# The bias of the exponentials formed from six columns, written as three spaced pairs, in an attention kernel with text and image keys

## The chip, the cores and the metric

One NeuronCore of one Trainium2 chip runs the kernel. The metric is device time of one execution in microseconds; the number given for a kernel is the median over its runs. Engines are PE (TensorE), DVE (VectorE), ACT (ScalarE), POOL (GpSimd) and SP (SyncE, which issues the DMAs). L760 is line 760 of the kernel's source.

## The reference

`x` is 2 x 2048 x 640, the context 2 x 154 x 1024, of which the last four tokens are image tokens; there are 20 heads of 32 columns, and 150 text tokens. All products are cut to what is computed:

```python
q = heads(x @ W_q); k_t, v_t = heads(text @ W_k), heads(text @ W_v)
probs_t = softmax(q k_t^T * attn_scale)                    # over 150 text tokens
text_out = probs_t v_t
qsem = l2norm(probs_t @ text); sem = qsem @ l2norm(ip)^T   # 4 image tokens
probs_ip = softmax(q k_ip^T * attn_scale + 0.5 * sem) * mask
out = (text_out + probs_ip v_ip) @ W_out + b_out + x
```

## The kernel before

A first stage (to about 116 us) loads the weights and the context, splits the weights into a high and a low f16 part, and builds tables of keys, values and context products, so that attention runs without the context itself. Then 32 tiles of 128 rows of `x` follow, 16 for each batch. Most of them run in loops over pairs of tiles; the first and the last pair of each batch are written out.

A tile has five groups `g` of four heads; `i` counts the groups of all tiles, and `par` alternates between two buffers. Each engine has its own program in a fixed order, and they meet in semaphores. For group `i` the steps are:

- PE forms the scores of four heads in two PSUM banks (`group_scores`, L1197), 154 columns a head.
- DVE reduces each head's 150 text scores to their maximum (`maxima`, L925) into `s_max`, waits for its own end, and multiplies by the row's factor `row_c` and by -1 into `s_bias`: this is the bias product, an instruction of the helper `ts` (L760). `par` picks one of two sets of four columns.
- ACT copies the four image scores of each head (L603), then takes four exponentials (`exps`, L709) with `scale=row_c` and one column of `s_bias` as bias, into `e`.
- PE transposes `e` (L1256). ACT copies the transpose as the high f16 part, DVE subtracts for the low part (`e_low`, L764). POOL splits the first 22 tokens' columns (`split_rest`, L501, L502, L505).
- PE multiplies by the tables (`main_product`, L1240, L1247); DVE multiplies by `e` and sums (`group_dots`, L941); ACT copies the results to `stats`.

PE's order in group `g` is: scores of group `i + 1` (they wait for the exponentials of group `i`), the transposes of group `i`, the main product of group `i - 1`. Into this the work of other tiles is woven. At `g == 0` PE transposes the finished rows of tile `n - 2` (L1209, L1210) and ACT copies them as the high part (`out_high`, L603). At `g == 1` DVE forms the low part right behind that group's bias product (`out_low`, L1002), and PE's output product (L1221, L1223) waits for it. At `g == 2` and `g == 3` DVE adds the residual (L1012). The tail of tile `n - 1` (norms, image softmax, L956 to L995) runs on DVE at `g == 1` and `g == 4`.

POOL's other work in a tile, in its own order: after the split of `g == 1` the residual input plus the output bias (`residual`, L490, 640 columns); after that of `g == 2` the row norms and the scaled rows of tile `n + 2` (`unit_rows`, L434, L439, L444, 640 columns) and the text output of tile `n - 1` (`text_part`, L484); after those of `g == 3` and `g == 4` a power (`norm_inverse`, L476).

All tiles of the loop lie in one SBUF tensor, `area`, cut into parts one behind the other; so most names in the profile are `area` and `ps` (PSUM).

Of the kernel before, what the change touches and what calls it, by code (L numbers as in the profile page):

```python
# [30 lines left out]
ACT = mybir.ActivationFunctionType  # L31
# [3 lines left out]
P = 128  # L35
# [9 lines left out]
def repeated(ap, axis, n):  # L45

    shape = list(ap.shape)
    shape[axis] = n
    return ap.broadcast_to(shape)


def xattn_program(nc, x, ctx, mask, w_q, w_k, w_v, w_k_ip, w_v_ip, w_out, b_out, out):
# [8 lines left out]
    HG = P // D  # L61
# [22 lines left out]
    with ExitStack() as stack:  # L84
        def sb(name, shape, dt=F32):
            return stack.enter_context(nc.sbuf_tensor(name, shape, dt))

        def sem(name):
            return stack.enter_context(nc.semaphore(name))
# [21 lines left out]
        x_sq, x_sqg, x_rn, row_n, row_c, row_ip = (  # L111
            sb(n, [P, 2]) for n in ("x_sq", "x_sqg", "x_rn", "row_n", "row_c", "row_ip"))
# [9 lines left out]
        def part(rows, *dims, dt=F32):  # L122
            n = 1
            for d in dims:
                n *= d
            words = n if dt == F32 else (n + 1) // 2
            view = area[0:rows, cut[0]:cut[0] + words]
            cut[0] += words
            assert cut[0] <= AREA
            if dt != F32:  # L130
                view = view.bitcast(dt)
            if len(dims) == 1:
                return view
            names = "abcd"[:len(dims)]
            return view.rearrange(f"p ({' '.join(names)}) -> p {' '.join(names)}",
                                  **dict(zip(names[1:], dims[1:])))
# [29 lines left out]
        e = part(P, NG, HG, T)  # L166
# [6 lines left out]
        oT = part(P, 2, CC + 1, P, dt=F16)  # L173
        x_res = part(P, 2, C)
        y = part(P, 2, C)
        s_max = part(P, 2, HG)
        s_bias = part(P, 2, HG)
        ege = part(P, 2, HEADS)
        ip_score = part(P, 2, HEADS, NIP)
        ip_kept = part(P, HEADS, NIP)  # L180
# [25 lines left out]
        def N(k):  # L206
# [24 lines left out]
        scores, max_ready, bias_ready, e_ready, rest_scaled, rest_hi, rest_lo = (  # L231
            sem(n) for n in ("scores", "max_ready", "bias_ready", "e_ready", "rest_scaled", "rest_hi",
                             "rest_lo"))
# [69 lines left out]
        def tiles(eng):  # L303

            for lo, hi, b in SEGMENTS:
                if hi - lo == 1:
                    for u in range(2):
                        yield lo * 2 + u, u, b, lo == b * PPB
                else:
                    with eng.Fori(lo, hi) as pair:  # L310
                        for u in range(2):
                            yield pair * 2 + u, u, b, False

        def known(n):
            return isinstance(n, int)
# [285 lines left out]
        def _(act):  # L601
            def copy(o, i, scale=1.0):
                return nc.scalar.activation(o, i, ACT.Copy, scale=scale)  # L603
# [16 lines left out]
            def q_high(n, u, bank):  # L620
                act.wait_ge(q_psum[bank], n + 1)
                if not before(n, 1):

                    act.wait_ge(ld_qs[1 - u], (n + u) * 128)
                copy(q_hl[:, HI, Q_COLS[bank]], ps_m[:, Q_COLS[bank]], Q_DOWN).then_inc(q_hi[bank], 1)
# [6 lines left out]
            for k in range(len(jobs)):  # L632
# [9 lines left out]
                if k == job_at("wv")[0]:  # L642
# [4 lines left out]
                    for hl in range(2):  # L647
                        for b in range(B):
                            for h in range(2):
                                r = slice(64 * h + 32 * b, 64 * h + 32 * b + TR)  # L650
                                vr = v_rest[r, hl, :].rearrange("p (n h d) -> p n h d", h=2, d=D)
                                for q in range(4):
                                    rows = slice(32 * q, 32 * q + TR)
                                    pairs = slice(h * NPR // 2, (h + 1) * NPR // 2)
                                    last = copy(t_rest[rows, hl, b, pairs, q % 2, 0:D], vr[:, :, q % 2, :])
# [42 lines left out]
            def exps(i, par, g, u, queries_of=None):  # L698

                act.wait_ge(max_ready, i + 1)  # L700
                src = ps[:, BANK_B:BANK_B + 2, 0:2 * TA].rearrange("p b (h t) -> p b h t", h=2)
                copy(ip_score[:, u, g * HG:(g + 1) * HG, :].rearrange("p (b h) n -> p b h n", b=2),
                     src[:, :, :, T:TA], row_ip[:, u:u + 1]).then_inc(ip_ready, 1)
                act.wait_ge(bias_ready, i + 1)
                if not (known(i) and i < NG):
                    act.wait_ge(dots, i - NG + 1)
                for j in range(HG):
                    src = ps[:, BANK_B + j // 2, (j % 2) * TA:(j % 2) * TA + T]
                    last = nc.scalar.activation(e[:, g, j, :], src, ACT.Exp, bias=s_bias[:, par, j:j + 1],  # L709
                                                scale=row_c[:, u:u + 1])  # L710
                    if j == 0 and queries_of:
                        q_high(*queries_of, 1)
                last.then_inc(e_ready, 1)
# [5 lines left out]
            def out_high(n):  # L719
                act.wait_ge(oT_psum, n + 1)  # L720
                if not before(n, 1):
                    act.wait_ge(y_psum, 2 * n)
                copy(oT[:, HI], ps_m[:, 0:C + P].rearrange("p (c s) -> p c s", c=CC + 1)
                     ).then_inc(oT_hi, 1)

            exps(0, 0, 0, 0)
            for n, u, _b, _f in tiles(act):
                for g in range(NG):
                    i = n * NG + g
                    par = (u * NG + g) % 2  # L730
                    if g == 0 and not before(n, 1) and not (known(n) and n + 1 >= NT):
                        q_high(n + 1, 1 - u, 0)
                    if g == 4 and loads_ahead(n):
                        x_high(n + 2)
                    e_high(i, par)
                    if not (known(i) and i == NT * NG - 1):
                        beside = g == 0 and not before(n, 1) and not (known(n) and n + 1 >= NT)
                        exps(i + 1, 1 - par, (g + 1) % NG, u if g < NG - 1 else 1 - u,
                             (n + 1, 1 - u) if beside else None)
                    copy_rest(i, par)  # L740
                    if not (known(i) and i < 1):
                        copy_stats(i - 1, (g - 1) % NG, u if g >= 1 else 1 - u)
                    if g == 0 and not before(n, 2):
                        out_high(n - 2)
                    if g == 1 and loads_ahead(n):
                        row_squares(n + 2, u)
                    if g == (3 if known(n) and n + 1 >= NT else 4) and not before(n, 1):
                        exp_ip(n - 1)
# [7 lines left out]
        def _(dve):  # L756
            def ts(o, i, s1, s2=None, op0=ALU.mult, op1=None):
                if s2 is None:
                    return nc.vector.tensor_scalar(o, i, s1, None, op0)
                return nc.vector.tensor_scalar(o, i, s1, s2, op0, op1 or ALU.mult)  # L760
# [8 lines left out]
            def link(ins):  # L769

                links[0] += 1
                ins.then_inc(fac_link, 1)
                dve.wait_ge(fac_link, links[0])
# [101 lines left out]
            for k in range(len(jobs)):  # L875
# [18 lines left out]
                if kind == "mask":  # L894
# [6 lines left out]
                    for hl in range(2):  # L901
                        for b in range(B):
                            last = nc.vector.tensor_copy(t_main[:, hl, b, :, D:W],
                                                         repeated(g_nat[:, hl, b:b + 1, 0:W - D], 1, HEADS))
                            for q in range(4):
                                rows, r = slice(32 * q, 32 * q + TR), slice(32 * b, 32 * b + TR)
                                last = nc.vector.tensor_copy(
                                    t_rest[rows, hl, b, :, q % 2, D:WR],
                                    repeated(g_rest[r, hl:hl + 1, 0:WR - D], 1, NPR))
# [11 lines left out]
            def maxima(i, par, g, u):  # L921

                dve.wait_ge(scores, i + 1)
                src = ps[:, BANK_B:BANK_B + 2, 0:2 * TA].rearrange("p b (h t) -> p b h t", h=2)
                nc.vector.tensor_reduce(s_max[:, par, :].rearrange("p (b h) -> p b h", b=2),  # L925
                                        src[:, :, :, 0:T], axis=AX_X, op=ALU.max).then_inc(max_ready, 1)
                dve.wait_ge(max_ready, i + 1)

                ts(s_bias[:, par, :], s_max[:, par, :], row_c[:, u:u + 1], -1.0).then_inc(bias_ready, 1)

            def e_low(i, par):
                dve.wait_ge(eT_hi, i + 1)
# [82 lines left out]

            dve.wait_ge(pip_zero, 1)
            dve.wait_ge(rowc_ready, 4)
            maxima(0, 0, 0, 0)
            for n, u, b, _f in tiles(dve):
                for g in range(NG):  # L1020
                    i = n * NG + g
                    par = (u * NG + g) % 2
                    if not (known(i) and i == NT * NG - 1):
                        if g == NG - 1:
                            dve.wait_ge(rowc_ready, 2 * n + 4)
                        maxima(i + 1, 1 - par, (g + 1) % NG, u if g < NG - 1 else 1 - u)
# [337 lines left out]
```

## Time and profile before

| | |
|---|---|
| median of 3 runs | 891.6 us (890.7 to 892.49) |
| span of the profiled execution | 890.8 us |
| PE busy | 773.2 us, 87% |
| DVE busy | 756.5 us, 85% |
| ACT busy | 585.0 us, 66% |
| POOL busy | 474.6 us, 53% |

The span runs from the first to the last instruction of one profiled execution; no other time of that execution is given, and the median of the runs lies 0.8 us above its span. Matmuls are pipelined and their ends are modelled, so a busy PE is not PE at its peak. The idle time before an instruction is put down to the instruction that released it.

### The profile page before, as it was taken

What the parts mean: (1) busy time and instruction counts of PE and PEld (TensorE: products, weight loads), DVE (VectorE), ACT (ScalarE), POOL (GpSimd) and SP (SyncE); (2) the same over time, 40 slices, a digit from 0 to 9 for tenths busy, and PEclk for the clock granted to TensorE, in tenths of its full rate; (3) what the DMA queues carried; (4) which work ended last, traced back from release to release, by engine and by line L of the source; (5) the groups of instructions that cost most, each with busy time, mean ns of one, the idle gap of its engine ahead of it and who ended that gap; (6) DMA issues with size and microseconds to landing.
All of it is one profiled execution on the core that took longest, in us unless ns stands there. A gap on an engine that the chain in (4) does not pass through costs nothing.

```text
span 890.8 us, 25667 instructions
## 1 busy us (share of the span) xinstructions
PE 773.2 (87%) x8509; PEld 656.0 (74%) x8509; DVE 756.5 (85%) x2583; ACT 585.0 (66%) x1593; POOL 474.6 (53%) x734
## 2 busy tenths in 40 slices
PE   5996747899999999999999999999999999999785
PEld 3664547787877788878888887778787877788663
DVE  5538957999999999999999999999999999999872
ACT  1122858677777777777777777777777777777640
POOL 1211035565656666656666666656565656666552
PEclk9997969999999999999999999999999999999987
DMA  8473121222222222222222222222222222222100
GB/s 326 163 187 119 31 75 31 61 76 73 71 69 71 70 70 70 70 70 74 74 76 75 76 75 75 61 59 60 72 74 72 71 69 71 70 70 56 54 31 30
DMA packets 49892, 70.10 MB, mean 79 GB/s; under 512 B 15320, under 2 KB 31720, under 8 KB 49840
## 3 DMA queue, kind: packets, MB, share of 16 engines
q1 hardware_dynamic: 49840, 69.45, 26.2%
q8 instruction: 28, 0.46, 0.2%
q14 instruction: 24, 0.20, 0.1%
HBM read 36.41 MB, written 10.49 MB: 53 GB/s over the span
## 4 chain that ended last, share of the span: by engine, by line
PE 57%; DVE 17%; ACT 6%; issue 5%; SPq 1%; DMA 0%; POOL 0%; DVEq 0%; ACTq 0%; POOLq 0%
PE ps L1185 14%; PE ps L1221 11%; PE ps L1240 11%; DVE area L760 6%; PE ps L1197 6%; DVE area L925 6%; ACT area L709 5%; PE ps L1256 4%; DVE area L1002 3%; PE ps L1209 2%; PE ps L1247 2%; PE ps L1223 2%; PE ps L1173 2%; PE ps L1263 1%; SPq L378 1%
## 5 line engine op out<-in xcount | busy, mean ns | idle before, releaser
L603 ACT ACTIVATE area<-ps 128x512 f16<-128x512 f32 (+7 forms) x624 | 273.6, 462 | 149.3 <-PE ps L1256 45.0
L709 ACT ACTIVATE area<-ps,area,row_c 128x150 f32<-128x150 f32 x640 | 256.3, 484 | 49.5 <-DVE area L760 47.6
L1240 PE MATMUL ps<-t_main,area 128*128 128x187 f16 x1920 | 202.5, 246 | 3.5 <-ACT area L603 2.8
L1221 PE MATMUL ps<-wo_hl,area 128*128 128x320 f16 x960 | 163.8, 305 | 44.8 <-DVE area L1002 44.8
L501 POOL TENSOR_TENSOR area<-area,p_up 128x128 f32<-128x128 f32 x160 | 63.9, 400 | 248.4 <-ACT area L709 237.4
L1240 PEld LDWEIGHTS ps<-t_main,area 128*128 128x128 f16 x1920 | 156.5, 98 | 17.4 <-issue 11.4
L941 DVE CUSTOM_DVE_ANT_0 area<-ps,area 128x150 f32<-128x150 f32 x640 | 160.7, 305 | 9.3 <-PE ps L1247 9.2
L925 DVE TENSOR_REDUCE area<-ps 128x4 f32<-128x600 f32 x160 | 125.1, 782 | 45.9 <-PE ps L1197 38.8
L764 DVE SCALAR_TENSOR_TENSOR area<-ps,area 128x512 f16<-128x512 f32 (+2 forms) x256 | 158.4, 649 | 2.1 <-ACT area L603 1.5
L1221 PEld LDWEIGHTS ps<-wo_hl,area 128*128 128x128 f16 x960 | 91.6, 99 | 82.6 <-DVE area L1002 50.3
L1185 PE MATMUL ps<-area,wq_hl 128*128 128x128 f16 x2400 | 146.1, 220 | 3.2 <-DVE area L764 3.2
L1185 PEld LDWEIGHTS ps<-area,wq_hl 128*128 128x128 f16 x2400 | 138.4, 99 | 7.9 <-issue 3.9
L476 POOL TENSOR_TENSOR area<-area,minus_half 128x10 f32<-128x10 f32 x64 | 125.1, 1955 | 8.0 <-DVE area L962 8.0
L760 DVE TENSOR_SCALAR area<-area,row_c 128x4 f32<-128x4 f32 x160 | 99.3, 621 | 5.7
L1197 PE MATMUL ps<-k_tab,area 128*128 128x154 f16 x640 | 69.4, 231 | 33.8 <-ACT area L709 19.4
L1256 PE MATMUL ps<-ident,area 128*128 128x128 f32 x640 | 96.8, 274 | 0.5 <-issue 0.5
L1197 PEld LDWEIGHTS ps<-k_tab,area 128*128 128x128 f16 x640 | 47.1, 97 | 53.6 <-issue 50.9
L1247 PE MATMUL ps<-t_rest,area 128*128 128x118 f16 x640 | 86.3, 217 | 0.0
L505 POOL TENSOR_TENSOR area<-area 128x128 f16<-128x128 f32 x160 | 68.5, 428 | 22.9
L1256 PEld LDWEIGHTS ps<-ident,area 128*128 128x128 f32 x640 | 68.7, 142 | 0.6 <-issue 0.6
L502 POOL TENSOR_TENSOR area<-area,p_up 128x128 f16<-128x128 f32 x160 | 63.9, 399 | 0.0
L1223 PE MATMUL ps<-wv_hl,area 128*128 128x320 f16 x192 | 58.3, 303 | 0.0
(110 smaller groups left out, 962.6 us busy)
## 6 DMA issues: line engine op xcount, KB each, us to landing
area<-area SPq DMA_DIRECT2D x512, 40.0 KB, 1.9
x_in<-in_x SPq DMA_DIRECT2D x32, 320.0 KB, 3.0
area<-in_x SPq DMA_DIRECT2D x32, 320.0 KB, 3.3
out<-area SPq DMA_DIRECT2D x32, 320.0 KB, 2.3
area<-in_L_xattn_W_k SPq DMA_DIRECT2D x2, 1280.0 KB, 10.3
area<-in_L_xattn_W_v SPq DMA_DIRECT2D x1, 2560.0 KB, 17.8
area<-in_L_xattn_W_k_ip SPq DMA_DIRECT2D x1, 2560.0 KB, 10.6
area<-in_L_xattn_W_v_ip SPq DMA_DIRECT2D x1, 2560.0 KB, 9.9
```

Source lines behind the costliest of these rows:

```text
L476: nc.gpsimd.tensor_tensor(n_inv[:, heads], n_sq[:, heads], minus_half[:, heads], ALU.pow).then_inc(ninv_ready, 1)
L603: return nc.scalar.activation(o, i, ACT.Copy, scale=scale)
L709: last = nc.scalar.activation(e[:, g, j, :], src, ACT.Exp, bias=s_bias[:, par, j:j + 1], scale=row_c[:, u:u + 1])
L760: return nc.vector.tensor_scalar(o, i, s1, s2, op0, op1 or ALU.mult)
L764: return nc.vector.scalar_tensor_tensor(out=o, in0=i, scalar=f, in1=high, op0=ALU.mult, op1=ALU.subtract)
L925: nc.vector.tensor_reduce(s_max[:, par, :].rearrange("p (b h) -> p b h", b=2), src[:, :, :, 0:T], axis=AX_X, op=ALU.max).then_inc(max_read ...
L941: last = nc.vector.tensor_tensor_reduce(out=e[:, g, j, :], in0=ps[:, BANK_N + j // 2, lo:lo + T], in1=e[:, g, j, :], scale=1.0, scalar=0.0 ...
L1185: last = nc.tensor.matmul(ps_m[:, k * P:(k + 1) * P], wq_hl[:, w_part, c, k * P:(k + 1) * P], xT[:, x_part, c, :], start=(first and k in ( ...
L1197: last = nc.tensor.matmul(ps[:, BANK_B + j // 2, (j % 2) * TA:(j % 2 + 1) * TA], q_stack[:, u, j, g * P:(g + 1) * P], k_tab[:, j, b, g, :] ...
L1221: nc.tensor.matmul(dst, oT[:, o_part, c, :], wo_hl[:, w_part, c, cols], start=((o_part, w_part) == PASSES[0] and c == 0), stop=False)
L1240: nc.tensor.matmul(ps[:, BANK_N + pr, hh * W:(hh + 1) * W], eT[:, par, e_part, j * P:(j + 1) * P], t_main[:, t_part, b, g * HG + j, :], st ...
L1256: last = nc.tensor.transpose(ps[:, BANK_T, j * P:(j + 1) * P], e[:, g, j, TR:T], ident[:])
```

## The change

`s_max` gets six columns for each `par` in place of four. The reduction still writes the first four; the two others are set to zero once, ahead of the first `maxima`. The bias product reads all six and writes them to `s_bias` as three pairs, each four columns apart. The exponentials take their columns from the first two pairs. The parts of `area` behind `s_bias` move by 20 columns of 4 bytes.

```diff
-        s_max = part(P, 2, HG)
-        s_bias = part(P, 2, HG)
+        s_max = part(P, 2, HG + 2)
+        s_bias = part(P, 2, HG // 2 + 1, HG)
...
-                    last = nc.scalar.activation(e[:, g, j, :], src, ACT.Exp, bias=s_bias[:, par, j:j + 1],
+                    last = nc.scalar.activation(e[:, g, j, :], src, ACT.Exp, bias=s_bias[:, par, j // 2, j % 2:j % 2 + 1],
                                                 scale=row_c[:, u:u + 1])
...
-                nc.vector.tensor_reduce(s_max[:, par, :].rearrange("p (b h) -> p b h", b=2),
+                nc.vector.tensor_reduce(s_max[:, par, 0:HG].rearrange("p (b h) -> p b h", b=2),
                                         src[:, :, :, 0:T], axis=AX_X, op=ALU.max).then_inc(max_ready, 1)
                 dve.wait_ge(max_ready, i + 1)
 
-                ts(s_bias[:, par, :], s_max[:, par, :], row_c[:, u:u + 1], -1.0).then_inc(bias_ready, 1)
+
+                ts(s_bias[:, par, :, 0:2], s_max[:, par, :].rearrange("p (b h) -> p b h", h=2),
+                   row_c[:, u:u + 1], -1.0).then_inc(bias_ready, 1)
...
             dve.wait_ge(rowc_ready, 4)
+            link(nc.vector.memset(s_max, 0.0))
             maxima(0, 0, 0, 0)
```

Here `HG` is 4 and `link` waits for the instruction's own end.

## Rows read from the trace of the kernel before

**Rows 1.** The page's first line: the span and the instructions in it.

```profile
span 890.8 us, 25667 instructions
```

**Rows 2.** Busy us and (instructions) of each engine in three stretches; PE clock, DMA.

```profile
166.80:822.00 655.20, 601.58 (x7057) 525.38 (x7056) 602.85 (x2156) 482.51 (x1317) 405.23 (x617) 1.00 0.24 70
```

**Rows 3.** Waits from 166.8 to 822.0: who waited for whom, us, times, longest.

```profile
PE ps L1221 <- DVE area L1002: 40.0, 28, 1.4
...
PE ps L1197 <- ACT area L709: 9.4, 28, 0.4
```

**Rows 4.** Groups by line and form, DVE: busy us, mean ns, idle before.

```profile
L760 DVE TENSOR_SCALAR area<-area,row_c 128x4 f32<-128x4 f32 x160 | 99.3, 621 | 5.7
```

**Rows 5.** Line L760: duration in ns, min/median/max, first and last start.

```profile
L760 DVE TENSOR_SCALAR area<-area,row_c x160: 229/230/1504, 116.8 to 853.9; 128x4 f32<-128x4 f32 x160
L760 DVE TENSOR_SCALAR area<-area,mask_sb x32: 235/236/239, 162.0 to 875.4; 128x20 f32<-128x20 f32 x32
```

**Rows 6.** DVE in order of time, one tile: start us, us, instruction [idle before].

```profile
407.00 0.78 DVE L925 TENSOR_REDUCE area<-ps 128x4 f32<-128x600 f32 x1 [0.56 <-PE ps L1197]
...
407.82 1.19 DVE L760 TENSOR_SCALAR area<-area,row_c 128x4 f32<-128x4 f32 x1
...
412.05 0.23 DVE L760 TENSOR_SCALAR area<-area,row_c 128x4 f32<-128x4 f32 x1
412.29 0.69 DVE L764 SCALAR_TENSOR_TENSOR area<-ps,area 128x512 f16<-128x512 f32 x1
...
424.22 0.78 DVE L925 TENSOR_REDUCE area<-ps 128x4 f32<-128x600 f32 x1
425.04 1.50 DVE L760 TENSOR_SCALAR area<-area,row_c 128x4 f32<-128x4 f32 x1
426.45 0.94 DVE L1002 TENSOR_TENSOR area<-ps,area 128x768 f16<-128x768 f32 x1
```

**Rows 7.** POOL in order of time, the same tile.

```profile
407.73 1.25 POOL L444 TENSOR_TENSOR area<-x_in,x_rn 128x640 f32<-128x640 f32 x1 [0.16 <-POOL x_rn L439]
...
411.98 1.96 POOL L476 TENSOR_TENSOR area<-area,minus_half 128x10 f32<-128x10 f32 x1
...
424.97 1.53 POOL L490 TENSOR_TENSOR area<-area,bias_sb 128x640 f32<-128x640 f32 x1
```

**Rows 8.** DVE in order of time, in a tail near the end.

```profile
857.21 0.24 DVE L979 TENSOR_REDUCE area<-area 128x20 f32<-128x80 f32 x1
857.48 1.57 DVE L981 TENSOR_TENSOR area<-area 128x80 f32<-128x80 f32 x1
```

**Rows 9.** POOL in order of time, the same stretch.

```profile
856.95 0.52 POOL L505 TENSOR_TENSOR area<-area 128x128 f16<-128x128 f32 x1
857.43 1.53 POOL L490 TENSOR_TENSOR area<-area,bias_sb 128x640 f32<-128x640 f32 x1
```

**Rows 10.** PE in order of time, the same tile as rows 6.

```profile
410.76 0.43 PE L1197 MATMUL ps<-k_tab,area 128*128 128x154 f16 x4 [0.42 <-ACT area L709]
...
414.28 0.43 PE L1197 MATMUL ps<-k_tab,area 128*128 128x154 f16 x4
...
425.74 0.28 PE L1263 MATMUL ps<-ident,area 128*128 128x128 f16 x2
...
427.45 0.72 PE L1221 MATMUL ps<-wo_hl,area 128*128 128x320 f16 x4 [1.44 <-DVE area L1002]
```

**Rows 11.** ACT in order of time, the same tile.

```profile
407.93 0.27 ACT L603 ACTIVATE area<-ps,row_ip 128x16 f32<-128x16 f32 x1
...
409.04 1.58 ACT L709 ACTIVATE area<-ps,area,row_c 128x150 f32<-128x150 f32 x4 [0.84 <-DVE area L760]
...
424.11 1.49 ACT L603 ACTIVATE area<-ps 128x148 f32<-128x148 f32 x3 [0.22 <-DVE area L941]
...
425.46 0.29 ACT L603 ACTIVATE area<-ps,row_ip 128x16 f32<-128x16 f32 x1
```

**Rows 12.** DVE in order of time, the first steps of a tail.

```profile
148.06 0.44 DVE L958 COPY area<-area 128x80 f32<-128x80 f32 x1
```

## The prediction

> **What bounds the kernel now.** I read the totals first, then the busy time of the middle of the run, then the chain and the waits there, and last the instructions of one tile on four engines. The profiled span is 890.8 us [rows 1]; the median of the three runs is 891.6 us, so I add 0.8 us to a span.
>
> The middle of the run, 655.2 us with 28 of the 32 tiles of 128 rows, is 655.2 / 28 = 23.40 us a tile. PE is busy for 601.58 us of it at a granted clock of 1.00, DVE for 602.85, ACT for 482.5, POOL for 405.2 [rows 2]. PE therefore stands still for 655.20 - 601.58 = 53.6 us, and the waits of the middle say where: 40.0 us, 28 times, ahead of the output product (L1221), released by the VectorE instruction that forms the low part of the output operand (L1002); and 9.4 us, 28 times, ahead of the scores (L1197), released by the exponentials (L709) [rows 3]. That is 49.4 of 53.6 us. So in this stretch PE is the bound, with two stops a tile, and both follow a bias product that was slow.
>
> The bias product is the VectorE instruction that the change rewrites. 160 of them are busy for 99.3 us, 621 ns on average [rows 4], yet the shortest takes 229 ns and the median 230 [rows 5]. If all took 0.229 they would cost 36.6 us; 62.6 us are something else. One tile shows what. At 425.04 a product takes 1.50 us and ends at 426.54; at 407.82 one takes 1.19 and ends at 409.01; at 412.05 one takes 0.23 [rows 6]. On POOL the residual addition (L490) runs from 424.97 to 426.50, and the scaling of the rows of x (L444) from 407.73 to 408.98; each slow product ends within 0.04 us of the end of the POOL instruction that had begun just ahead of it. The third product ran wholly inside a POOL instruction too (the powers of L476, 411.98 to 413.94) and was not held [rows 7]. So some POOL instructions hold it and some don't.
>
> Which VectorE instructions are held is seen where the tail of a tile meets L490: a reduction of 80 columns of one SBUF tensor takes 0.24 beside L505, and the subtraction behind it, which reads two SBUF tensors, takes 1.57 us and ends at 859.05, just behind L490, which ends at 858.96 [rows 8, 9]. The four-column product reads only one SBUF tensor besides its column of factors, and is held nevertheless.
>
> The Trainium skill, "SBUF — State Buffer", section "Who interferes with whom", names a path between VectorE and SBUF that GpSimd shares under an exclusive lock, and lists as its users instructions with two SBUF inputs and one-source instructions in a two-port mode. The trace agrees for both held kinds; the pass beside L476 it does not explain.
>
> **The change, part by part.**
> (1) The product's form. It reads six columns in place of four and writes three pairs, each four columns apart. No row shows this form. If it is no longer held it costs what an unheld one costs: at least 0.229 us, the least of four columns, at most 0.239, the most of the product with twenty columns [rows 5]. I take 0.23. If it is held as before, nothing is gained: the two ends are 0 and all that the stalls cost. I take the unheld end. My reason is the form: I suppose that the held four-column product reads its one source in two halves at once, as if it were two inputs, since a plain reduction of one tensor is not held. Six columns that touch go out as one run of six (the program of before encodes touching rows as one run: the reduction's output, two by two in the code, stands there as four). Six read in halves of three columns do not fall on three written pairs.
>
> The Trainium skill, "Advanced Engine Details and Errata", section "VectorE Performance Modes", asks for the two-port form that the outermost counts of source and destination be both even, or both odd and equal. With six against three the form is lost, and by that the sum below stands; with three against three, which is how the diff writes both sides, it is kept and the time is 891.6 us. That second reading is rival (a).
>
> (2) The stop ahead of the output product. Behind the reduction at 424.22 the product starts at 425.04; an unheld one lets its follower start 0.24 later (412.05 to 412.29), so L1002 starts at 425.28 in place of 426.45, 1.17 us earlier [rows 6]. Its other input, ACT's high part, is the second of the three copies (148, 768 and 512 columns) that run from 424.11 to 425.60 [rows 11]; even at the end of all three the gain would be 426.45 - 425.60 = 0.85. By their columns the second ends some two thirds in, at about 425.1, so I take 1.17. PE is free at 425.74 + 0.28 = 426.02 and now waits until 427.45 [rows 10]; it would wait until 426.28. A stop of 0.26 us stays, as L925, an unheld product and L1002 in a row take longer than PE's work between. There are 30 such products (the two in the last tiles included): 30 x 1.17 = 35.1 us.
>
> (3) The stop ahead of the scores. It is 0.42 us at 410.76, so PE was free at 410.34 [rows 10]. Everything up to there now comes 1.17 us earlier, so PE asks at 409.17. The reduction of 407.00 [rows 6] moves to 405.83, its unheld product ends at about 406.88; ACT's small copy of 407.93 moves to 406.76 and ends at 407.03; the four exponentials (1.58 us) run to 408.61 [rows 11]. That is 0.56 ahead of PE's request, so the whole stop goes: 9.4 us [rows 3]. Of the second hold (0.96 or 0.80 us) the rest was already covered by PE's own queue.
>
> (4) The two extra columns are zeroed by one memset on VectorE, once, ahead of the first maximum, with a wait on its own end. Its cost is a few tenths at most (below any effect here), hidden if VectorE waits for the first scores anyway. The reduction now writes the same four values beside them, and the exponentials read the same single columns at another address; I put nothing on either. No DMA, PE, ACT or POOL instruction is added or moved.
>
> Sum: 35.1 + 9.4 = 44.5 us off, span 846.3, time **847 us**. VectorE's load per tile falls by about 2.2 us, so it is no new bound; ACT and POOL were below 18 us a tile [rows 2].
>
> Bounds: PE's idle time of the middle is 53.6 us, and two stops of the last tiles come on top; more than 55 can hardly be gained, so 836 us is the floor. On the other side, 0.85 in place of 1.17 in (2) gives back 30 x 0.32 = 9.6 us: 857 us, rounded up to 858 for the memset and the product's own price.
>
> **Rivals.**
> (a) The change does not do what it says: the new form is held like the old. Against it stand six columns against three rows; for it, that the code writes both sides as three pairs. Time 891.6, within 0.2%.
> (b) The hold goes, but another takes its place. The first steps of a tile's tail, behind the dots, now come 1.17 us earlier on VectorE, while POOL's splits beside them come only about 0.8 earlier, since the exponentials that they follow would start from the end of ACT's small copy, 425.75 [rows 11], and not from the product's, 426.54. So they meet at other places, and a copy among these steps has taken 0.44 us in one tile [rows 12]. VectorE has 0.56 us idle behind them, ahead of 407.00 [rows 6]; if holds eat that and as much as 0.44 us beyond it in each of 30 tiles, 13 us are lost, and with (2) at 0.85 23 us: 860 to 870.
> (c) Slower: the new form is held by every POOL instruction it meets, L476 too, on top of the old holds. The product of 412.05 would then end at 413.94 [rows 7] and its exponentials, 1.58 us [rows 11], at about 415.6, and PE, which starts the next scores at 414.28, would stop for about 1.4 us [rows 10]: 30 x 1.4 = 42 us more, 934 us. It decides from the point where this hold passes the slack there, some 0.2 us. Against it: the median product takes 230 ns although POOL runs L476 twice a tile, and more columns alone did not hold the twenty-column product (239 at most) [rows 5].
>
> **How the numbers follow.** As forecast, 838 to 858: 0.77. Below 838: 0.02. Rival (b), 858 to 870: 0.09. Rival (a): 0.08. Rival (c) or another loss: 0.04. The range 836 to 866 holds the forecast and the better part of (b), about 0.83. A measurement of this kernel tells about 0.2% from no change: faster 0.77 + 0.02 + 0.09 = 0.88, same 0.08, slower 0.04.
>
> **What would show it.** All 160 products near 0.23 us, also beside L490 and L444; the waits of L1221 on L1002 at about 0.26 us each, those of L1197 on L709 gone; a tile of 23.40 - 1.17 - 0.34 = 21.9 us, PE busy the same 21.5 us in it. Products still of 1.0 to 1.5 us would refute (1); short products with a time above 866 would refute (2) or (3), and the wait that grew would name the reason.

## The result, and the profile after

The changed kernel takes 839.69 us (median of 4 runs, 838.05 to 840.85) against 892.05 us: ratio 0.9408, 95% interval 0.939 to 0.9427, 52.4 us less. The prediction was 847 us in a range of 836 to 866. The profiled span fell from 890.8 to 838.1 us [rows 1].

The changed kernel's totals, from the first part of the page (busy us, share of the span, instructions):

```profile
span 838.1 us, 25668 instructions
PE 767.4 (92%) x8509; PEld 657.9 (78%) x8509; DVE 695.8 (83%) x2584; ACT 579.7 (69%) x1593; POOL 475.1 (57%) x734
```

DVE lost 60.7 us of work. All of it, and a little more, is in the bias product, here from the groups by line and form (busy us, mean ns, idle before) and from line L760 alone (min/median/max):

```profile
L760 DVE TENSOR_SCALAR area<-area,row_c 128x6 f32<-128x6 f32 x160 | 35.1, 220 | 5.7
...
L760 DVE TENSOR_SCALAR area<-area,row_c x160: 219/220/221, 115.4 to 802.3; 128x6 f32<-128x6 f32 x160
```

The 99.3 us of [rows 4] became 35.1, and the longest of the 160 takes 221 ns where one of four columns took up to 1504 [rows 5]. They still run beside the same POOL instructions. One tile, DVE and then POOL, in order of time:

```profile
382.36 0.78 DVE L925 TENSOR_REDUCE area<-ps 128x4 f32<-128x600 f32 x1
383.17 0.22 DVE L760 TENSOR_SCALAR area<-area,row_c 128x6 f32<-128x6 f32 x1
383.31 0.95 DVE L1004 TENSOR_TENSOR area<-ps,area 128x768 f16<-128x768 f32 x1
...
387.24 0.78 DVE L925 TENSOR_REDUCE area<-ps 128x4 f32<-128x600 f32 x1 [0.78 <-PE ps L1200]
388.05 0.22 DVE L760 TENSOR_SCALAR area<-area,row_c 128x6 f32<-128x6 f32 x1
388.30 0.69 DVE L764 SCALAR_TENSOR_TENSOR area<-ps,area 128x512 f16<-128x512 f32 x1
```

```profile
383.11 1.54 POOL L490 TENSOR_TENSOR area<-area,bias_sb 128x640 f32<-128x640 f32 x1
...
387.97 1.25 POOL L444 TENSOR_TENSOR area<-x_in,x_rn 128x640 f32<-128x640 f32 x1 [0.16 <-POOL x_rn L439]
```

Both products begin less than 0.1 us after the POOL instruction, as in [rows 6, 7], and both are done long before it: 383.39 against 384.65, 388.27 against 389.22. L1004 is the old L1002.

The middle of the run holds the same 28 tiles in 605.9 us, 21.64 us a tile in place of 23.40, and PE runs the same matmuls in it. As in [rows 2], the busy times are those of PE, its weight loads, DVE, ACT and POOL, and the clock stands behind them:

```profile
166.10:772.00 605.90, 597.31 (x7058) 527.27 (x7056) 544.64 (x2157) 477.27 (x1318) 405.68 (x617) 1.00 0.26 76
```

PE stands still for 605.90 - 597.31 = 8.6 us there, where it was 53.6. Its busy time is 4.3 us less with the same matmuls, as more of them overlap now. The 45.0 us of idle time and these 4.3 us make the 49.3 us that the stretch lost. Of the waits of [rows 3] one is left in this stretch (L1224 is the old L1221); that of the scores on the exponentials is gone:

```profile
PE ps L1224 <- DVE area L1004: 4.0, 24, 0.2
```

Where the time was saved is read on PE in the same tile:

```profile
383.87 0.27 PE L1266 MATMUL ps<-ident,area 128*128 128x128 f16 x2
384.31 0.85 PE L1224 MATMUL ps<-wo_hl,area 128*128 128x320 f16 x5 [0.17 <-DVE area L1004]
...
390.28 0.30 PE L1226 MATMUL ps<-wv_hl,area 128*128 128x320 f16 x1
390.41 0.43 PE L1200 MATMUL ps<-k_tab,area 128*128 128x154 f16 x4
```

From the start of the last transposes ahead of it (L1266, the old L1263) to the start of the output product it is 0.44 us; before it was 427.45 - 425.74 = 1.71 [rows 10]. That stop gave 1.27 us. The scores (L1200) now start 0.13 us after the start of the product's last matmul (L1226), that is 0.17 us before the end that the profile models for it: matmuls overlap. Before, the scores began 0.42 us after that end, so this stop gave 0.42 + 0.17 = 0.59 us in such a tile.

### The profile page after: what moved, and what is told of

It reads as the page before. It is cut to its first block, busy times and chain, and to the rows that moved or that the text cites. A ratio compares the mean times of both kernels' runs of the same rounds, so it can differ in the third digit from the quotient of the medians.

```text
span 838.1 us, 25668 instructions
## 1 busy us (share of the span) xinstructions
PE 767.4 (92%) x8509; PEld 657.9 (78%) x8509; DVE 695.8 (83%) x2584; ACT 579.7 (69%) x1593; POOL 475.1 (57%) x734
## 4 chain that ended last, share of the span: by engine, by line
PE 69%; DVE 9%; issue 3%; SPq 2%; ACT 2%; POOL 1%; DMA 0%; POOLq 0%; DVEq 0%; ACTq 0%
PE ps L1224 15%; PE ps L1188 15%; PE ps L1243 14%; PE ps L1259 6%; PE ps L1200 6%; DVE area L925 3%; DVE area L1004 3%; PE ps L1250 3%; PE ps L1226 3%; PE ps L1212 3%; SPq L378 2%; PE ps L1176 2%; PE ps L1266 2%; ACT area L709 1%; DVE area L760 1%
## 5 line engine op out<-in xcount | busy, mean ns | idle before, releaser
L603 ACT ACTIVATE area<-ps 128x512 f16<-128x512 f32 (+7 forms) x624 | 275.7, 465 | 151.8 <-PE ps L1259 53.6
L1224 PE MATMUL ps<-wo_hl,area 128*128 128x320 f16 x960 | 162.1, 303 | 6.5 <-DVE area L1004 5.9
L764 DVE SCALAR_TENSOR_TENSOR area<-ps,area 128x512 f16<-128x512 f32 (+2 forms) x256 | 158.7, 650 | 3.3 <-ACT area L603 1.5
L476 POOL TENSOR_TENSOR area<-area,minus_half 128x10 f32<-128x10 f32 x64 | 125.2, 1957 | 7.7 <-DVE area L964 7.7
L1224 PEld LDWEIGHTS ps<-wo_hl,area 128*128 128x128 f16 x960 | 91.3, 99 | 43.2 <-DVE area L1004 11.9
L1200 PE MATMUL ps<-k_tab,area 128*128 128x154 f16 x640 | 69.5, 231 | 25.0 <-ACT area L709 10.0
L1200 PEld LDWEIGHTS ps<-k_tab,area 128*128 128x128 f16 x640 | 48.9, 98 | 38.6 <-issue 33.5
L1250 PEld LDWEIGHTS ps<-t_rest,area 128*128 128x128 f16 x640 | 57.9, 98 | 0.0
L1226 PE MATMUL ps<-wv_hl,area 128*128 128x320 f16 x192 | 57.9, 302 | 0.0
```

What stands on the lines that cost most here:

```text
L476: nc.gpsimd.tensor_tensor(n_inv[:, heads], n_sq[:, heads], minus_half[:, heads], ALU.pow).then_inc(ninv_ready, 1)
L764: return nc.vector.scalar_tensor_tensor(out=o, in0=i, scalar=f, in1=high, op0=ALU.mult, op1=ALU.subtract)
L1200: last = nc.tensor.matmul(ps[:, BANK_B + j // 2, (j % 2) * TA:(j % 2 + 1) * TA], q_stack[:, u, j, g * P:(g + 1) * P], k_tab[:, j, b, g, :] ...
L1224: nc.tensor.matmul(dst, oT[:, o_part, c, :], wo_hl[:, w_part, c, cols], start=((o_part, w_part) == PASSES[0] and c == 0), stop=False)
L1250: last = nc.tensor.matmul(dst, rT[:, par, pr, :], t_rest[:, t_part, b, 2 * g + pr], start=False, stop=(t_part == 1), skip_group_check=True)
```

## The experiments

**What in the form ends the hold.** A product is called held where it lasts until the POOL instruction beside it ends. Three kernels take the changed kernel and alter only how the six columns lie. Six columns written as two rows of three:

```diff
-        s_bias = part(P, 2, HG // 2 + 1, HG)
+        s_bias = part(P, 2, 2, HG)
...
-                ts(s_bias[:, par, :, 0:2], s_max[:, par, :].rearrange("p (b h) -> p b h", h=2),
+                ts(s_bias[:, par, :, 0:3], s_max[:, par, :].rearrange("p (b h) -> p b h", h=3),
```

> Six columns read as one run, written as two spaced rows of three in place of three spaced pairs. Theory (counts): a product is held beside L490 and L444 when the outermost counts of what it reads and writes are both even, or odd and equal; six and two are even, so 30 products take about 1.5 us and 28 about 1.0 to 1.2, and the time is that of before, 892 us. Rival (spacing): any write in spaced rows escapes: all 160 at 0.22 us, 840 us. Rival (columns): six columns suffice: 840 us.

891.51 us, ratio 0.9988 (0.997 to 1.0007). Six columns written as one run:

```diff
-        s_bias = part(P, 2, HG // 2 + 1, HG)
+        s_bias = part(P, 2, HG + 2)
...
-                ts(s_bias[:, par, :, 0:2], s_max[:, par, :].rearrange("p (b h) -> p b h", h=2),
+                ts(s_bias[:, par, :], s_max[:, par, :],
```

> Six columns read as one run and written as one run. Counts: six and six, held as before, 892 us. Spacing: held as before, 892 us. Columns: all products at 0.22 us, 840 us.

891.99 us, ratio 0.9999 (0.9979 to 1.0018). Three pairs read and three pairs written:

```diff
-        s_max = part(P, 2, HG + 2)
+        s_max = part(P, 2, HG // 2 + 1, HG)
...
-                ts(s_bias[:, par, :, 0:2], s_max[:, par, :].rearrange("p (b h) -> p b h", h=2),
+                ts(s_bias[:, par, :, 0:2], s_max[:, par, :, 0:2],
```

> The maxima stand in three spaced pairs too, so that three pairs are read and three pairs written; the six values and their places in the bias are those of the changed kernel. Counts: three and three are odd and equal, held as before, 892 us. Spacing and columns: all products at 0.22 us, 840 us. If an odd count alone were enough: 840 us.

891.56 us, ratio 1.0002 (0.9983 to 1.002). The three products by line and form, in this order, each from its own kernel:

```profile
L760 DVE TENSOR_SCALAR area<-area,row_c 128x6 f32<-128x6 f32 x160 | 99.5, 622 | 5.7
```

```profile
L760 DVE TENSOR_SCALAR area<-area,row_c 128x6 f32<-128x6 f32 x160 | 99.8, 624 | 5.7
```

```profile
L760 DVE TENSOR_SCALAR area<-area,row_c 128x6 f32<-128x6 f32 x160 | 99.8, 623 | 5.7
```

All three are held as four columns were (99.3 us, 621 ns). The number of columns does nothing, spaced rows do nothing, and an odd count of rows does nothing as long as the read has the same count. Only six read as one run against three written rows escapes. The last of the three is the rule of rival (a), and it is right for a read that stands in three spaced pairs; the changed kernel escapes because its six columns touch. The pattern that the trace keeps with each product bears this out: the changed kernel's read is one run of six and its write three rows of two, where the last of the three reads and writes three rows of two. The kernel's time stands unchanged in all three, so the zeroing, the shift of the later parts and the new places of the bias columns cost nothing that can be measured.

**Whether the two stops add up.** The new form for one group alone; the products of the other groups read four columns and write two spaced pairs.

```diff
-                ts(s_bias[:, par, :, 0:2], s_max[:, par, :].rearrange("p (b h) -> p b h", h=2),
-                   row_c[:, u:u + 1], -1.0).then_inc(bias_ready, 1)
+                if g == 2:
+                    ts(s_bias[:, par, :, 0:2], s_max[:, par, :].rearrange("p (b h) -> p b h", h=2),
+                       row_c[:, u:u + 1], -1.0).then_inc(bias_ready, 1)
+                else:
+                    ts(s_bias[:, par, 0:2, 0:2], s_max[:, par, 0:HG].rearrange("p (b h) -> p b h", h=2),
+                       row_c[:, u:u + 1], -1.0).then_inc(bias_ready, 1)
```

> The new form for the product of group 2 alone, the one that meets L490; the other groups' products read four columns and write two spaced pairs. Theory: two stops of PE that add up. The output product's stop goes (30 times 1.27 us, 38 us), the scores' stop stays as it was (0.43 or 0.59 us a tile): 854 us, with 28 products still at 1.0 to 1.2 us. Rival (the stops are tied): as PE comes earlier to the scores while the product of group 3 still ends with L444, the scores' stop grows by what POOL does not come earlier, some 0.4 us a tile: 865 us.

855.01 us, ratio 0.9582 (0.9546 to 0.9619), 37.0 us less. With `g == 3` in place of `g == 2`:

> The new form for the product of group 3 alone, the one that meets L444; the product of group 2 is held beside L490 as before. Theory (two stops that add up): the scores' stop goes, 0.43 or 0.59 us in each of 28 tiles, 14 us: 878 us. Rival (the gain there is given back): VectorE and PE reach the next tile's output product earlier, but that product's hold ends with L490, and if POOL does not come earlier by as much, part of the 14 us goes into the output product's stop: 880 to 892 us.

877.85 us, ratio 0.9847 (0.9832 to 0.9862), 13.9 us less. Each keeps the other's stop at its old size: the waits of the middle, first with the form in group 2 (L1204 is the old L1197), then with it in group 3 (L1228 is the old L1221, L1008 the old L1002):

```profile
PE ps L1204 <- ACT area L709: 9.8, 29, 0.4
PE ps L1228 <- DVE area L1008: 3.9, 23, 0.2
```

```profile
PE ps L1228 <- DVE area L1008: 40.2, 28, 1.5
```

37.0 + 13.9 = 50.9 us, against 52.1 for both, with the changed kernel run beside the second of them:

> The changed kernel itself, for comparison on this chip: 840 us.

839.67 us, ratio 0.9411 (0.9398 to 0.9424). The two stops add up, as the 1.2 us between the sums lie within the intervals; neither rival, by which part of a gain would be given back in the other stop, holds.

**The hold seen from POOL's side.** The kernel before, with its old product, and POOL's residual addition moved by one group:

```diff
-                    if g == 1 and not before(n, 2):
+                    if g == 0 and not before(n, 2):
                         residual(n - 2, u)
```

> The kernel before, with the old form of the product, and POOL's residual addition (L490) one group earlier, where POOL had some 4.5 us idle. Theory (the hold is made by the meeting with L490): the 30 products of 1.5 us are short now, 28 of 1.0 to 1.2 us stay, and the output product's stop falls to 0.2 to 0.3 us. The time falls by up to 38 us, to 854 us; less if L490 now meets the two-input instructions of the tail, which have been held once each for 1.57 us: up to 1.5 us a tile, 854 to 885 us. Rival (the product of group 2 is slow for its own place, behind that reduction and ahead of L1004): its 30 stay at 1.5 us, 892 us.

861.03 us, ratio 0.9651 (0.9631 to 0.9672), 30.8 us less. (The expectation's L1004 is L1002 in this kernel.) The old form is quick at the old place, and what L490 meets now is slower. One tile, DVE (the third row is the product that was slow, 425.04 of [rows 6]) and POOL:

```profile
410.36 0.40 DVE L760 TENSOR_SCALAR area<-area,mask_sb 128x20 f32<-128x20 f32 x1
...
414.47 0.78 DVE L925 TENSOR_REDUCE area<-ps 128x4 f32<-128x600 f32 x1 [0.15 <-PE ps L1197]
415.28 0.23 DVE L760 TENSOR_SCALAR area<-area,row_c 128x4 f32<-128x4 f32 x1
```

```profile
409.18 1.55 POOL L490 TENSOR_TENSOR area<-area,bias_sb 128x640 f32<-128x640 f32 x1
```

The longest product is 1194 ns now: the 30 of 1.5 us are gone, those beside L444 stay. The product with twenty columns, never over 239 ns before [rows 5], ends with L490 (410.76 and 410.73). So it is the meeting that costs, not the place behind the reduction. Missing to the gain of the form in group 2 alone are 37.0 - 30.8 = 6.2 us. Of the 32 products with twenty columns 29 now end within 0.04 us behind L490, and all 32 take 13.0 us in place of 7.6:

```profile
L760 DVE TENSOR_SCALAR area<-area,mask_sb 128x20 f32<-128x20 f32 x32 | 13.0, 407 | 3.9 <-DVE area L989 1.9
```

On PE, 4.8 of the 6.2 us stand ahead of the transposes of the finished rows (L1209, L1210), some of which now wait for VectorE's work behind the tail (L764). From the start of the matmul in front to their own start they take 27.4 us in the 28 tiles of the middle; with the form in group 2 alone it is 22.6. The other 1.4 us are within the intervals of the two runs.

**The stop that stays.** Two kernels take on the 0.17 us ahead of the output product. The first turns two orders round:

```diff
@@ ACT, group 0
+                    if g == 0 and not before(n, 2):
+                        out_high(n - 2)
                     if not (known(i) and i < 1):
                         copy_stats(i - 1, (g - 1) % NG, u if g >= 1 else 1 - u)
-                    if g == 0 and not before(n, 2):
-                        out_high(n - 2)
@@ DVE, group 1: out_low(n - 2) now ahead of maxima(i + 1, ...)
```

> The changed kernel with one order turned round: at the first group of a tile ACT copies the high part of the output operand ahead of the group's results, and at the second VectorE forms the low part ahead of the maxima. Theory: the stop of 0.17 us that the output product still has in each of 30 tiles goes, as the low part is ready some 0.4 us earlier, and the exponentials of group 2, some 0.9 us later, still end ahead of PE's next scores: 5 us less, 835 us. Rival: the maxima come a full 0.9 us later, the exponentials pass PE's request by some tenths, and the stop only moves to the scores: 840 us or more.

840.05 us, ratio 0.9412 (0.9397 to 0.9426): no gain over 839.67. Neither account named the place. The stop at the output product is gone, and one of 0.29 us stands at the main product:

```profile
384.87 0.65 PE L1243 MATMUL ps<-t_main,area 128*128 128x187 f16 x6 [0.29 <-ACT area L603]
...
386.06 0.28 PE L1266 MATMUL ps<-ident,area 128*128 128x128 f16 x2
386.18 0.30 PE L1224 MATMUL ps<-wo_hl,area 128*128 128x320 f16 x1
```

The main product waits for ACT's copy of the results, which the new order puts behind the 768-column copy. The scores, where the rival saw the loss, do not wait. The second kernel leaves the orders and splits the low part:

```diff
-                nc.vector.tensor_tensor(oT[:, LO], ps_m[:, 0:C + P].rearrange("p (c s) -> p c s", c=CC + 1),
-                                        oT[:, HI], ALU.subtract).then_inc(oT_lo, 1)
+                for c0, c1 in ((0, 4), (4, CC + 1)):
+                    nc.vector.tensor_tensor(oT[:, LO, c0:c1],
+                                            ps_m[:, c0 * P:c1 * P].rearrange("p (c s) -> p c s", c=c1 - c0),
+                                            oT[:, HI, c0:c1], ALU.subtract).then_inc(oT_lo, 1)
...
-                        pe.wait_ge(oT_lo, n + 1)
+                        pe.wait_ge(oT_lo, 2 * n + 1)
+                    if h == 0 and (o_part, w_part) == PASSES[-1]:
+                        pe.wait_ge(oT_lo, 2 * n + 2)
```

> The changed kernel with the low part of the output operand in two instructions, 512 columns (the whole of the first PSUM bank) and 256, and the output product waiting for the first alone ahead of its first pass, and for the second ahead of its third. Theory: the output product may start some 0.25 us earlier, its stop of 0.17 us in 30 tiles goes, 5 us less: 835 us. Rival: the second instruction costs VectorE some 0.1 us a tile and PE meets the next wait (the scores, or the main product) instead: 838 to 840 us.

831.69 us, ratio 0.9334 (0.9311 to 0.9357): 8 us below the changed kernel's 839.67, and the fastest version here. PE in one tile, the old L1221 being L1228:

```profile
381.87 0.28 PE L1270 MATMUL ps<-ident,area 128*128 128x128 f16 x2
382.05 0.85 PE L1228 MATMUL ps<-wo_hl,area 128*128 128x320 f16 x5
```

From the transposes to the output product it is 0.18 us now, 0.44 in the changed kernel: 0.26 us in each of 30 tiles is 7.8 us, which accounts for the gain. The expected 5 us had counted only the 0.17 us of shown idle time.

## Why the prediction was right or wrong

- **What bounds the kernel: right.** PE's stops were the time to be had. They went from 53.6 to 8.6 us in the middle, PE's matmuls stayed, and the granted clock stayed at 1.00.
- **(1) The product's form: right,** 220 ns against the 230 taken. The reason given, halves of three columns that do not fall on three pairs, stays an argument: no run shows where a read is cut, and three written pairs alone do not free the product, as three spaced pairs read and three written are held. What the tried forms show is that the two outermost counts decide: the number of spaced rows, or the number of columns where they touch. Of six columns, 6 read and 6 written, 6 and 2, 3 and 3 are held, 6 and 3 are not; the products of four columns in the kernels with one group changed, 4 and 2, are held too. By the Trainium skill, "Advanced Engine Details and Errata", section "VectorE Performance Modes", the two-port form needs both counts even, or both odd, above one, and equal. The runs agree with that in all five forms.
- **(2) The output product's stop: mechanism right, mis-sized.** 1.17 us was taken, 1.27 measured; 30 times that is 38.1 against 35.1 us, and the experiment with group 2 alone gave 37.0. The 0.10 us lie in the start of L1004. It was taken from a follower of another kind (L764, 0.24 us after the product's start); L1004 starts 0.14 us after it, at 383.31. For the same reason the stop that stays is 0.17 us, not 0.26.
- **(3) The scores' stop: mechanism right, the size too small.** The term of 9.4 us measured 13.9 in the experiment with group 3 alone. The idle time shown ahead of PE was taken as the price. But unhindered scores start 0.17 us before the end of the matmul in front, and a stop costs that overlap as well: 0.42 + 0.17 = 0.59 us in 12 of the 28 tiles, and 0.43 in the 16 where 0.26 was shown. Together that is 14.0 us.
- **(4) The extra columns and the shift: right;** the three held kernels carry such columns and shifts and stand at the time of before.
- **The sum.** 38.1 + 13.9 = 52.0 us explains the 52.4 us of the medians; forecast were 44.5. Both terms came out too small, so no error hid another. The floor of 836 us, from PE's idle time, is near the result, since nearly all of that idle time went; but idle time as shown is no strict floor, as (3) shows, and the kernel with the low part in two lies below it, at 831.69.
- **The rivals.** (a) is refuted for this form and true for a spaced read. (b) has a grain of truth: in the first steps of the tail the copy takes 301 ns on average in place of 196, and the product with the factor 285 in place of 227. But two others got shorter, L962 (now L964) from 321 to 166 ns and L956 (now L958) from 249 to 196, and these steps and the reciprocal among them (L959) take 38.8 us in all in place of 40.4. They meet POOL at other places, as (b) has it, but lose no time by it, and VectorE stays idle behind them (0.78 us ahead of 387.24). (c) did not happen: the product is not held beside L476, old form or new.

## What to carry to other kernels

A tiny VectorE instruction whose longest time is six times its median, and whose long ones end each time with a GpSimd instruction that began just ahead of them, was held by it here. In this kernel it was freed by giving its read and its write outermost counts that do not match (one even, one odd), or by moving the GpSimd instruction, which moves the hold to what it meets next. What a hold is worth is read at the bounding engine, stop by stop; on PE, the overlap of the two matmuls around the stop is added to the idle time shown.

## What the runs showed that was not expected

- Shown idle time on PE understates a stop by the overlap of successive matmuls, whose ends are modelled: 0.17 us for the 320-column product here, 0.09 where a stop of 0.17 us was taken away and 0.26 gained. Times from start to start show the whole of it.
- The powers of L476 do not hold the product. They take 1.96 us, longer than L490, and in the kernel before 60 four-column products ran their 0.23 us wholly inside one, that of [rows 6, 7] among them. The Trainium skill, "SBUF — State Buffer", section "Who interferes with whom", has the first of the two block the other for its whole instruction; L490 and L444 agree with that, L476 does not. No run shows why.
- The form that is not held is also a little quicker than the unheld old one, 220 against 229 ns, with two columns more.
